# Flag bounds by TensorE transposes, one store from ScalarE's queue, later read-backs and a sixth PSUM bank in a two-layer graph-attention kernel

**Profile.** One profiled execution on the slowest core, in us unless ns is written; L12 is line 12 of the kernel. 1 busy time (PEld: TensorE's weight loads), 2 busy tenths in 40 slices (PEclk: granted clock), 3 DMA queues, 4 the chain that ended last, 5 costly groups with the idle time before them and its releaser, 6 DMA issues.

```text
span 1679.8 us, 24688 instructions
## 1 busy us (share of the span) xinstructions
PE 1631.6 (97%) x7473; PEld 735.8 (44%) x7473; DVE 1029.7 (61%) x2507; ACT 444.7 (26%) x975; POOL 171.9 (10%) x189
## 2 busy tenths in 40 slices
PE   7899999999999999999999999999999999999966
PEld 3344444444444444444444444444444444444421
DVE  6888576655655555556665665656665665555624
ACT  3133322222222222222222222222222222222304
POOL 2333300000000000000000000000000000000035
PEclk9999999999999999999999999999999999999977
DMA  7455465555555555555555555555555555555879
GB/s 238 125 157 135 127 163 125 125 127 120 120 121 121 121 120 124 124 131 131 131 131 125 125 125 125 121 129 131 125 125 126 118 121 120 123 119 111 230 190 333
DMA packets 414149, 232.52 MB, mean 138 GB/s; under 512 B 343968, under 2 KB 343968, under 8 KB 413984
## 3 DMA queue, kind: packets, MB, share of 16 engines
q1 hardware_dynamic: 411552, 223.69, 54.8%
q0 software_dynamic: 2560, 8.39, 1.6%
HBM read 115.08 MB, written 33.56 MB: 88 GB/s over the span
## 4 chain that ended last, share of the span: by engine, by line
PE 88%; DVE 5%; POOL 2%; issue 2%; DMA 1%; SPq 1%; ACT 0%; POOLq 0%; DVEq 0%; ACTq 0%
PE bank L1088 87%; POOL v L556 2%; DVE h1t L757 1%; DVE stats L734 1%; DVE rows L745 1%; DVE rows L750 1%; SPq L351 1%; DMA v<-in_L_gnn_Wk_dram 1%; DMA v<-wh_scratch,idx_all 0%; POOL rstd L512 0%; DVE wijf L807 0%; DMA wh_scratch<-whs 0%; DVE v L762 0%; DMA h1t<-h1s 0%; DVE h1t L843 0%
## 5 line engine op out<-in xcount | busy, mean ns | idle before, releaser
L1088 PE MATMUL bank<-v,work 128*128 128x512 f16 x3072 | 693.5, 379 | 0.0
L1088 PE MATMUL bank<-ht,tb 128*128 128x512 f16 x3072 | 693.1, 379 | 0.0
L1088 PEld LDWEIGHTS bank<-ht,tb 128*128 128x128 f16 x3072 | 300.6, 98 | 362.4
L1088 PEld LDWEIGHTS bank<-v,work 128*128 128x128 f16 x3072 | 300.5, 98 | 362.3 <-DMA work<-gmat 0.7
L936 DVE CUSTOM_DVE_ANT_0 rows<-bank,rows 128x512 f32<-128x512 f32 x256 | 174.6, 682 | 346.1 <-PE bank L1088 346.0
L633 ACT ACTIVATE rows<-rows,shift 128x512 f32<-128x512 f32 x256 | 181.4, 709 | 408.5 <-DVE shift L946 408.5
L874 DVE SCALAR_TENSOR_TENSOR gmat<-rows,gmat 128x512 f16<-128x512 f32 x256 | 195.6, 764 | 4.2 <-ACT gmat L667 4.2
L930 DVE MAX8 cm<-rows 128x8 f32<-128x512 f32 x256 | 175.6, 686 | 0.2 <-DVE r_all L869 0.2
L933 DVE FIND_INDEX8 ci<-cm,rows 128x8 uint32<-128x512 f32 x256 | 175.3, 685 | 0.0
L667 ACT ACTIVATE gmat<-rows 128x512 f16<-128x512 f32 x256 | 154.9, 616 | 15.6 <-DMA work<-gmat 13.2
L653 ACT ACTIVATE whs<-bank 128x512 f32<-128x512 f32 x32 | 19.1, 597 | 405.9 <-PE bank L1088 405.9
(11 more groups left out here) (100 smaller groups left out, 676.7 us busy)
## 6 DMA issues: line engine op xcount, KB each, us to landing
rows<-in_adj_dram SPq DMA_DIRECT2D x256, 256.0 KB, 3.1
rows<-in_x_dram SPq DMA_DIRECT2D x8, 1024.0 KB, 6.2
tt_scratch<-rows SPq DMA_DIRECT2D x8, 1024.0 KB, 5.2
tb<-tt_scratch SPq DMA_DIRECT2D x32, 256.0 KB, 2.6
xt<-in_x_dram SPq DMA_DIRECT2D x32, 256.0 KB, 3.0
out_dram<-x SPq DMA_DIRECT2D x32, 256.0 KB, 3.5
wh_scratch<-whs SPq DMA_DIRECT2D x31, 256.0 KB, 3.4
ht<-out_dram SPq DMA_DIRECT2D x15, 512.0 KB, 4.9
```

The source lines that it names most:

```text
L1088: ins = nc.tensor.matmul(dst, a, b, start=first and n == 0 and m == 0, stop=last and n == len(cs) - 1 and m == 2)
```

**Timings so far.**

| what | value |
|---|---|
| median of three runs | 1683.84 us |
| profiled execution, its own time | 1681.68 us |
| its span | 1679.8 us |
| TensorE busy | 1631.6 us, 97% |
| VectorE busy | 1029.7 us, 61% |
| ScalarE busy | 444.7 us, 26% |
| POOL busy | 171.9 us, 10% |
| TensorE's share of the chain that ended last | 88% |
| moved by DMA | 232.52 MB, mean 138 GB/s |

**Task.**

```python
def layer0(h, adj, Wq, bq, Wk, bk, Wv, bv):          # h is (4096, 512), adj is (4096, 4096)
    a = (h @ Wq + bq) @ (h @ Wk + bk).T / sqrt(512) + adj + adj
    return softmax(a, axis=-1) @ (h @ Wv + bv)

def layer1(h, adj, weight, linear_i, linear_j):      # 8 heads of 64
    wh = (h @ weight).reshape(n, 8, 64)
    e = leaky_relu((wh * linear_i).sum(2)[:, None, :] + (wh * linear_j).sum(2)[None, :, :], 0.2)
    e = e + ((1.0 - adj) * -1e10)[:, :, None]
    return einsum('ijh,jhf->ihf', softmax(e, axis=1), wh).reshape(n, 512)

x = x + layer0(relu(layernorm(x)), adj, ...)
x = x + layer1(relu(layernorm(x)), adj, ...)
```

**Patch.** Of the flag's bounds, the maximum over the partitions is no longer taken by POOL but by three TensorE transposes into one PSUM row and a VectorE reduction; the tensors of the flag shrink to one partition. Tile 30's wh is stored by ScalarE right after its eviction. SyncE issues the seven x1 read-backs of tiles 16 to 29 after the last transposes and not between them, and the wait for all score blocks moves behind the transposes. The one-hot matrix is built after tile 31's `h1t`. Six banks are opened for the seeds, the sixth after `turn` of tile 31.

```diff
-SEEDS = 5
+SEEDS = 6
@@ SyncE
             def last_product(ta, tl):
-                sp.wait_ge(qk_done, NB * NT)
                 for g in range(NB):
-                    if g == NB - 1:
-                        send_wh(tl)
                     transpose(ta, g)
-                    if g < NB - 1:
-                        if g == NB - 2:
-                            sp.wait_ge(x1_out, 16 * (NT - 2))
-                        load_x1(2 * LAST_LAG + g)
                     if g == 2:
                         sp.wait_ge(idx16_ok, 1)
                         sp.dma_start(idx_dram, idx16[:, :]).then_inc(idx16_out, 16)
                     if g == 3:
                         send_x1(tl)
-                        sp.wait_ge(p_lo, NB * (NT - 1))
-                        ...
+                sp.wait_ge(qk_done, NB * NT)
+                sp.wait_ge(p_lo, NB * (NT - 1))
+                sp.wait_ge(idx16_out, 16)
+                sp.dma_start(idx_row, idx_dram...partition_broadcast(P)).then_inc(idx_row_in, 16)
+                sp.wait_ge(x1_out, 16 * (NT - 2))
+                for n in range(2 * LAST_LAG, NT // 2 - 1):
+                    load_x1(n)
@@ POOL
-            def reduce_over_rows():
-                pool.wait_ge(red_ok, 1)
-                nc.gpsimd.partition_all_reduce(redall[:, :], red[:, :], P, RMAX).then_inc(redall_ok, 1)
             def first_gathers():
-                reduce_over_rows()
@@ ScalarE, after wh_evict(tl)
+                    if tl.t == NT - 2:
+                        act.wait_ge(wh_ok, tl.t + 1)
+                        act.dma_start(wh_rows[tl.t], whs[:, :]).then_inc(wh_out, 16)
@@ VectorE
             def set_flag():
-                dve.wait_ge(redall_ok, 1)
+                dve.wait_ge(redt_mm, 1)
+                link(nc.vector.tensor_reduce(redall[:, 0:3], redt_ps[0:1, 0:3 * P].rearrange("a (k p) -> a k p", p=P), AX.X, ALU.max))
+                settle()
+                dve.sem_inc(redall_ok, 1)
                 ...
@@ VectorE, step
                 if last and ta is not None:
                     idx_out()
+                    set_flag()
...
                     nc.vector.scalar_tensor_tensor(tile_of(h1t[:, 1]), turn_ps[:, :], 0.0, ...)
+                    if ta is None:
+                        make_one_hot()
...
-            main_phase(dve, step, (chain,), (2 * per_step,), before=all_argmax, between=between)
+            main_phase(dve, step, (chain,), (2 * per_step,), before=all_argmax)
@@ TensorE
             def open_bank(t):
-                pe.wait_ge(x1_ok, NT - 1)
                 pe.wait_ge(s_done, NB * NT)
+                pe.wait_ge(x1_ok, NT if t == 5 else NT - 1)
...
+            def transpose_bounds():
+                pe.wait_ge(red_ok, 1)
+                for k in range(3):
+                    ins = nc.tensor.transpose(redt_ps[0:1, k * P:(k + 1) * P], red[:, k:k + 1], ident[:, :])
+                ins.then_inc(redt_mm, 1)
...
                             transpose_argmax()
+                            transpose_bounds()
                         product(ta, g)
...
                 if g == 1:
+                    pe.wait_ge(redall_ok, 1)
                     turn(tl)
...
-            for t in range(SEEDS):
+            for t in range(SEEDS - 1):
                 open_bank(t)
             turn(ta)
+            open_bank(SEEDS - 1)
             layer1(ta)
...
-                    if t >= 1 and t - 1 + SEEDS < NT:
-                        open_bank(t - 1 + SEEDS)
+                    if t >= 2 and t - 2 + SEEDS < NT:
+                        open_bank(t - 2 + SEEDS)
```

More of the change, by code:

```diff
@@ L63, in build @@
     ALU, ACT, AX = mybir.AluOpType, mybir.ActivationFunctionType, mybir.AxisListType
-    RMAX = bass.bass_isa.ReduceOp.max
     ds = bass.ds
@@ L122, in build @@
         red = sb("red", [P, 4], f32)
-        redall = sb("redall", [P, 4], f32)
-        flagf = sb("flagf", [P, 2], f32)
-        flag = sb("flag", [P, 1], i32)
+        redall = sb("redall", [1, 4], f32)
+        flagf = sb("flagf", [1, 2], f32)
+        flag = sb("flag", [1, 1], i32)
         vraw = v[:, :, :, :].rearrange("p b a c -> p (b a c)").bitcast(f32)
@@ L157, in build @@
         wt_ps, g_ps, fold_ps, v_ps, t_ps = bank[2:8], bank[2:6], bank[6], bank[0:4], bank[4:8]
-        idxt_ps, fix_ps, turn_ps = bank[6], bank[0:SEEDS], bank[7]
+        idxt_ps, redt_ps, fix_ps, turn_ps = bank[6], bank[7], bank[0:SEEDS], bank[7]
         big = flat_ht
@@ L201, in build @@
         dve_stood, pool_stood, sp_stood = sem("dve_stood"), sem("pool_stood"), sem("sp_stood")
-        red_ok, redall_ok, flag_ok = sem("red_ok"), sem("redall_ok"), sem("flag_ok")
+        red_ok, redt_mm, redall_ok, flag_ok = sem("red_ok"), sem("redt_mm"), sem("redall_ok"), sem("flag_ok")
         aij_zero, wh_zero = sem("aij_zero"), sem("wh_zero")
@@ L418, in last_product @@
                         send_x1(tl)
-                        sp.wait_ge(p_lo, NB * (NT - 1))
-                        sp.wait_ge(idx16_out, 16)
-                        sp.dma_start(idx_row, idx_dram.rearrange("t p -> (t p)").partition_broadcast(P))\
-                            .then_inc(idx_row_in, 16)
+                sp.wait_ge(qk_done, NB * NT)
+                sp.wait_ge(p_lo, NB * (NT - 1))
+                sp.wait_ge(idx16_out, 16)
+                sp.dma_start(idx_row, idx_dram.rearrange("t p -> (t p)").partition_broadcast(P)).then_inc(idx_row_in, 16)
+                sp.wait_ge(x1_out, 16 * (NT - 2))
+                for n in range(2 * LAST_LAG, NT // 2 - 1):
+                    load_x1(n)
             def last_layer1(tl):
@@ L876, in p_low, with make_one_hot, set_flag @@
                                                ALU.mult, ALU.subtract).then_inc(p_lo, 1)
+            def make_one_hot():
+                dve.wait_ge(idx_row_in, 16)
+                nc.vector.tensor_scalar(one_hot, idx_row, pcol[:, 0:1], 1.0 / LATE_UP, op0=ALU.is_equal,
+                                        op1=ALU.mult).then_inc(one_hot_ok, 1)
+            def set_flag():
+                dve.wait_ge(redt_mm, 1)
+                link(nc.vector.tensor_reduce(redall[:, 0:3], redt_ps[0:1, 0:3 * P].rearrange("a (k p) -> a k p", p=P), AX.X, ALU.max))
+                settle()
+                dve.sem_inc(redall_ok, 1)
+                link(nc.vector.tensor_tensor(flagf[:, 0:1], redall[:, 1:2], redall[:, 2:3], ALU.add))
+                settle()
+                link(nc.vector.tensor_scalar(flagf[:, 0:1], flagf[:, 0:1], 4.0 * D, 200.0, op0=ALU.mult, op1=ALU.add))
+                settle()
+                link(nc.vector.tensor_tensor(flagf[:, 1:2], flagf[:, 0:1], redall[:, 0:1], ALU.add))
+                settle()
+                nc.vector.tensor_scalar(flag[:, :], flagf[:, 1:2], 0.0, None, op0=ALU.is_gt).then_inc(flag_ok, 1)
             def idx_out():
@@ L1165, in open_bank @@
             def open_bank(t):
-                pe.wait_ge(x1_ok, NT - 1)
                 pe.wait_ge(s_done, NB * NT)
+                pe.wait_ge(x1_ok, NT if t == 5 else NT - 1)
                 if t >= SEEDS:
                     pe.wait_ge(sum_ok, t - SEEDS + 1)
-                nc.tensor.matmul(fix_ps[t % SEEDS][:, :], w1p[:, 0, 0, 0:P], w1p[:, 0, 0], start=True, stop=False)                    .then_inc(opened, 1)
+                nc.tensor.matmul(fix_ps[t % SEEDS][:, :], w1p[:, 0, 0, 0:P], w1p[:, 0, 0], start=True, stop=False)\
+                    .then_inc(opened, 1)
             def transpose_argmax():
```

**After the run.** The edit saved 0.67% of the run time.

The changed kernel took 1671.0 us (median of seven runs, 1666.92 to 1672.37), the kernel before beside it 1682.33 us (median of seven, 1678.0 to 1685.09). The ratio is 0.9933 with a 95% interval of 0.9923 to 0.9943, a gain of 11.3 us. The profiled execution has a span of 1669.8 us, 10.0 us less than before.

A forecast was written before the change was run, and what follows sets the result against it. POOL's indirect gathers after tile 31's rsqrt were taken to set the end. Starting that rsqrt 11.1 us earlier (3.9 without the 7.2 us wait) gave 1683.84 - 11.1 = 1672.7; predicted 1673 us, 8 in 10 between 1667 and 1682.

The forecast's parts named there:

- two waits: On POOL before the partition maximum (9.91 us) and tile 31's rsqrt (7.2 us): read as code changes, both should go.
- The sum: Rsqrt of tile 31 on POOL starts 11.1 us earlier, at 1619.6, so 1683.84 - 11.1 = 1672.7 us.
- the eight gathers: POOL's gathers before tile 31's rsqrt: run from 1609.4 to 1619.4 after the store lands at 1608.4; rsqrt follows at 1619.6.
- The earlier store: Tile 30's wh stored at about 1604, landing at 1608.4: gain of 3.9 us even without the 7.2 us wait going.
- The 24 gathers behind the rsqrt: POOL's indirect gathers after tile 31's rsqrt, which set the end: the sum assumes they keep their pace, though they may not.
- The seven read-backs: 512 KB each, in the gathers' stretch: cost 9.0 us if nothing hides them; most should run between 1610 and 1630.
- The strongest way to the other side: The 7.2 us belong to the gathers and stay, read-backs fall wholly on the path: 1688.9 us; slower by over 0.5%: 0.09.

**Why the prediction was right.**

The prediction was 1673 us, and 1671.0 us was measured, 11.3 us less than the kernel before. The main cause of the gain is that POOL no longer takes a partition maximum in front of its gathers. With the maximum alone put back into the changed kernel, its result read by nothing, it took 1680.76 us, 9.8 us more; with only the flag moved to TensorE and VectorE the kernel before took 1674.14 in place of 1681.9 us, so the flag is worth 7.8 us by itself. The instruction is busy for 0.39 us. What costs is the wait of 7 to 12.5 us that the next plain POOL operation shows (11.5 us of the longest and all of the others with no semaphore outstanding). In the kernel before that operation is the rsqrt of tile 31, whose input was ready at 1618.1 us and which started at 1630.68; all of layer 1's last tile and 24 of the 32 gathers stand behind it. The rest, some 3 us from 1674.14 to 1671.0, came with the earlier store and the later read-backs together.

- The prediction read two waits, 9.91 us before the maximum and 7.23 us before the rsqrt, as POOL changing code, and said that both would go. Both went, but only the second had stood on the path: the first was over before the store landed, which is what the gathers wait for. When the maximum was moved into idle time with a dummy operation behind it, the dummy waited 7.79 us, neither rsqrt did, and the time was 1670.49 us. That it is code is an inference: the profile only shows a wait without a releaser, and the DMA queues for instructions moved the same 37 packets in the kernel before, in the changed kernel and with the maximum put back, so no extra transfer of code is seen. The Trainium skill, GPSIMD Engine Reference, section Instruction dispatch, says that the first call of a freshly loaded kernel pays some 6 us, with no instruction in the profile to show for it. It does not say whether a partition maximum or the operation after it forces such a load. The shortest wait here, 5.74 us, agrees with its figure; the longer ones, up to 12.54 us, are beyond it.
- The sum had the rsqrt start 11.1 us earlier. It started 11.7 us earlier, at 1618.96, but for another reason than the sum had. The sum let the eight gathers end last, at 1619.4, with the store landing in the 4.45 us of before. It landed in 2.1 us, with the read-backs out of its way, the gathers ended at 1617.65, and the rsqrt waited for its statistics, 1618.75. A store still earlier would therefore not have brought the rsqrt forward.
- The earlier store was to give 3.9 us even if the wait stayed. That was mis-sized: with the store alone moved the kernel took 1679.96 us, 1.9 us less than before, because among the read-backs the store needed 6.8 us to land. In the changed kernel it needed 2.1 us. How the 3 us divide between the store and the read-backs is open, since no run had the read-backs late and the store at its old place.
- The 24 gathers behind the rsqrt were to keep their pace. They did, taking 32.4 us from the rsqrt to the issue of the last one, before 33.4.
- The seven read-backs were to cost up to 9 us if nothing hid them. They cost little. Most of them ran between 1610 and 1630, as forecast, where the engines moved 376 and 389 GB/s in place of 191 and 141. With the read-backs put back between the transposes the kernel took 1673.28 us, so moving them late is no loss.
- The sum had no term for the end behind the gathers. From the issue of the last gather to the end it was 15.8 us and became 18.4 us: 2.6 us were given back. The DMA engines are full from 1640 to 1660, at 371 and 403 GB/s, and an output store of 512 KB lands in 9.6 in place of 7.9 us. Where exactly each of the 2.6 us comes from was not isolated. The later read-backs are not most of it: from the last gather's landing to the end it was 7.8 us before and 10.6 in the changed kernel, 8.0 with the maximum put back (read-backs late, POOL late) and 9.0 with only the flag moved (read-backs early, POOL early). So this part grew as POOL came earlier.

That the forecast came so near is in part luck. In the profiled executions the terms are 11.7 us earlier at the rsqrt, 0.9 in the gathers and 2.6 back, which gives the 10.0 us of the spans; the medians differ by 11.3 us. The sum's 11.1 us left out the last two, and they partly cancel.

The strongest way to the other side, that the wait belongs to the gathers, is refuted by the kernel with only the flag moved, in which the rsqrt followed the eighth gather 0.03 us later. The sixth PSUM bank gave nothing: with five the changed kernel took 1671.05 us.

**What to carry to other kernels.**

A wait that the profile gives to "issue" and no semaphore, on POOL around a partition maximum, is a cost of its own, here 15 to 32 times the 0.39 us that the instruction is busy. It stands in front of the maximum and again in front of the plain operation that comes next. Either take the maximum elsewhere (three TensorE transposes and a reduction on VectorE, 1.04 us here) or put it, with a dummy plain operation behind it, where POOL idles: both gave the same time here. But "issue" alone proves nothing: the first gather's row says it too where it waited for the store, which only the landing time shows. And once a wait is cut, read which one is second: here the statistics came 1.1 us behind the gathers' end, so that the other parts of the change could add only a few microseconds. Two traces hint that near the new time POOL's start no longer sets the end by itself: with the maximum in idle time the rsqrt started 1.4 us later than in the changed kernel, at 1620.36, and the span was the same 1669.8 us. With one profiled execution of each, that is not shown.

**What the runs showed of the hardware.**

- The longer waits around the maximum stand where the DMA traffic is higher. In front of it: 5.74 us at 108 GB/s, 9.91 at 288, 10.10 at 301. Behind it: 7.01 us at 74 GB/s, 7.23 at 69, 7.79 at 102, 12.54 at 312. That the traffic makes them longer is read from these seven, not shown by a run that changed the traffic alone.
- The wait in front of the maximum can hide behind a wait for a semaphore: with the input late, the maximum started 0.13 us after its input was ready.
- The indirect gathers between the maximum and the rsqrt showed no such wait. With the maximum put back the first gather started at 1606.99 us, in the changed kernel at 1607.63, both 1.0 us after the store had landed. The store landed 4.4 us after that maximum ended, so a wait up to that length would have been hidden; one of the 7 us that a plain operation shows would not.
- A store of 256 KB landed in 2.1 us at a DMA share of 0.5, in 4.5 us behind SyncE's read-backs, and in 6.8 us from ScalarE's queue among them. Of the 4.3 us by which that last one was issued earlier, 2.0 were left when it had landed.
